# The first batch's feed-forward loads and the signs of w1, moved behind the fourth group's stack

## The diff under test

In SyncE's program of the first batch the two halves of w1, and b1, wo, bo and b2, are issued after the stacks of groups 2 and 3 and the load of the next batch's context, and no longer before them. In VectorE's first pass the signs of w1, the two signals behind them and the wait for the other loads stand after `take_odd(n, 1)`, and no longer after `take_v(n, 4, ...)`. The instructions are the same.

```diff
             load_x(1, xn, x_loaded)
             stack(1)
+            stack(2)
+            sp.wait_ge(v_ready, NV)
+            load_ctx(1)
+            stack(3)
             sp.wait_ge(alpha_ready, 2)
             for half in range(2):
                 sp.dma_start(w1t_raw[half], w1_t[:, half, :]).then_inc(w1t_loaded, 16)
...
             sp.dma_start(wo[:], wo_t).then_inc(ffn_loaded, 16)
             sp.dma_start(bo_s[:], bo_row).then_inc(ffn_loaded, 16)
             sp.dma_start(b2_s[:], b2_row).then_inc(ffn_loaded, 16)
-            stack(2)
-            sp.wait_ge(v_ready, NV)
-            load_ctx(1)
-            stack(3)
...
                 take_v(n, 4, bank[1], p)
-                if first:
-                    dve.wait_ge(w1t_loaded, 32)
-                    for half in range(2):
-                        signs(w1t_raw[half], w1_sign[:, half, :], stage[:])
-                    nc.vector.memset(row_max[:], 0.0).then_inc(xn2_free, 16)
-                    nc.vector.memset(dve_idle, 0.0).then_inc(signs_ready, 1)
-                    dve.wait_ge(ffn_loaded, 64)
-                else:
+                if not first:
                     check_sums(p, 1)
...
                 if first:
                     k_low(n + 1, 0, bank[0])
                 take_odd(n, 1)
-                if not first:
+                if first:
+                    dve.wait_ge(w1t_loaded, 32)
+                    for half in range(2):
+                        signs(w1t_raw[half], w1_sign[:, half, :], stage[:])
+                    nc.vector.memset(row_max[:], 0.0).then_inc(xn2_free, 16)
+                    nc.vector.memset(dve_idle, 0.0).then_inc(signs_ready, 1)
+                    dve.wait_ge(ffn_loaded, 64)
+                else:
                     add_b2(p)
                 if not last:
                     q_low(n + 1, 0, bank[1])
```

## What the kernel has to compute

```python
def reference(x, ctx, mask, Wq, bq, Wk, bk, Wv, bv, Wo, bo, w1, b1, w2, b2):
    # x (8, 512, 256), ctx (8, 1024, 256), mask (8, 512, 1024), 16 heads of 16 channels
    n = layernorm(x)
    q, k, v = heads(n @ Wq.T + bq), heads(ctx @ Wk.T + bk), heads(ctx @ Wv.T + bv)
    attn = softmax(q @ k.T * 0.25 + mask)
    x = x + merge(attn @ v) @ Wo.T + bo
    h = gelu(layernorm(x) @ binarize(w1).T + b1)      # w1 (1024, 256)
    return x + h @ binarize(w2).T + b2                # w2 (256, 1024)

def binarize(w):
    return mean(abs(w), axis=1, keepdims=True) * sign(w)
```

## The kernel as it stood

| what | value |
|---|---|
| time, median of 3 runs | 747.88 us (747.7 to 752.57) |
| the profiled execution's own time | 750.35 us |
| span of the profile | 748.6 us |
| TensorE busy (PE) | 731.0 us, 98% |
| ScalarE busy (ACT) | 597.8 us, 80% |
| VectorE busy (DVE) | 467.4 us, 62% |
| the six feed-forward loads on SyncE's queue | 36.37 to 40.50 us |
| the four sign operations of w1 on VectorE | 0.68, 1.22, 0.69, 1.23 us; from 44.67 to 48.60 us |
| granted clock of TensorE at 45 to 60, 60 to 70, 70 to 80, 80 to 90 us | 1.00, 0.93, 0.90, 1.00 |
| 16 copies of one stack | 128 KB (k) and 64 KB (q) each |

### Its profile

One profiled execution on the slowest core, in us unless ns is written; L12 is line 12 of the kernel. 1 busy time (PEld: TensorE's weight loads), 2 busy tenths in 40 slices (PEclk: granted clock), 3 DMA queues, 4 the chain that ended last, 5 costly groups with the idle time before them and its releaser, 6 DMA issues.

```text
span 748.6 us, 16443 instructions
## 1 busy us (share of the span) xinstructions
PE 731.0 (98%) x6106; PEld 350.6 (47%) x6106; DVE 467.4 (62%) x936; ACT 597.8 (80%) x679; POOL 16.9 (2%) x21
## 2 busy tenths in 40 slices
PE   9998999999999999999999999999999999999996
PEld 6532343374334733356333653337433473333485
DVE  4551486467854687447775478646785468655876
ACT  3597798968998599985999679896899869999963
POOL 0000000000000000000000000000000000000000
PEclk9999999999999999999999999999999999999998
DMA  8995498335981378623894238923597037871001
GB/s 270 162 222 132 108 206 156 95 57 148 183 176 33 51 189 184 131 56 82 167 188 124 48 123 172 153 92 56 140 199 165 1 55 185 173 178 57 1 1 60
DMA packets 42195, 93.23 MB, mean 125 GB/s; under 512 B 10928, under 2 KB 23728, under 8 KB 38832
## 3 DMA queue, kind: packets, MB, share of 16 engines
q1 hardware_dynamic: 42032, 92.52, 56.6%
q10 hardware_dynamic: 128, 0.26, 0.3%
HBM read 38.21 MB, written 4.19 MB: 57 GB/s over the span
## 4 chain that ended last, share of the span: by engine, by line
issue 95%; PE 3%; DVE 1%; POOL 0%; POOLq 0%
PE slot L405 1%; PE bank L427 1%; PE slot L427 1%; POOL rstd L289 0%; DVE ctx_s L947 0%; DVE ctx_s L1099 0%; DVE ctx_s L1110 0%; POOLq L291 0%; PE bank L358 0%; POOLq L289 0%; DVE flag L1297 0%; POOL minus_half L284 0%; DVE small L1295 0%; POOLq L1391 0%
## 5 line engine op out<-in xcount | busy, mean ns | idle before, releaser
L791 ACT ACTIVATE probs<-slot 128x1024 f32<-128x1024 f32 x512 | 483.3, 1030 | 48.1 <-PE slot L381 45.5
L392 PE MATMUL bank<-probs,v_aug 128*32 128x512 f32 x2048 | 255.1, 598 | 0.1
L381 PE MATMUL slot<-q_stack,k_stack 64*128 64x512 f32 x1024 | 178.9, 438 | 6.9 <-ACT probs L791 5.1
L381 PEld LDWEIGHTS slot<-q_stack,k_stack 64*128 64x128 f32 x1024 | 82.8, 184 | 161.4 <-ACT probs L791 131.5
L392 PEld LDWEIGHTS bank<-probs,v_aug 128*32 128x32 f32 x2048 | 55.6, 109 | 96.9 <-issue 73.5
L405 PE MATMUL slot<-x_parts,w_sign 128*128 128x512 f32 x256 | 72.1, 414 | 0.0
L341 PE MATMUL bank<-wv,ctx_s 128*32 128x256 f32 x1024 | 67.6, 383 | 0.0
L802 ACT ACTIVATE hf<-slot,b_s,alpha 128x512 f32<-128x512 f32 x48 | 36.6, 776 | 30.7 <-DVE h_parts L1083 28.3
L405 PEld LDWEIGHTS slot<-x_parts,w_sign 128*128 128x128 f32 x256 | 45.8, 188 | 14.6 <-issue 7.4
L416 PEld LDWEIGHTS slot<-w_sign,h_parts 128*128 128x128 f32 x384 | 50.1, 188 | 4.9 <-DVE h_parts L1083 2.2
L416 PE MATMUL slot<-w_sign,h_parts 128*128 128x256 f32 x384 | 52.0, 283 | 0.0
(11 more groups left out here) (130 smaller groups left out, 592.4 us busy)
## 6 DMA issues: line engine op xcount, KB each, us to landing
k_stack<-k_split SPq DMA_DIRECT2D x200, 128.0 KB, 4.7
q_stack<-q_split SPq DMA_DIRECT2D x252, 64.0 KB, 2.8
stage<-in_mask SPq DMA_DIRECT2D x16, 512.0 KB, 4.6
xnT<-in_mask SPq DMA_DIRECT2D x16, 512.0 KB, 5.7
ctx_s<-in_ctx_t SPq DMA_DIRECT2D x7, 1024.0 KB, 5.1
k_stack<-k_split SPq DMA_DIRECT2D x112, 64.0 KB, 2.3
xn<-in_x SPq DMA_DIRECT2D x9, 512.0 KB, 3.6
y<-in_x SPq DMA_DIRECT2D x7, 512.0 KB, 4.7
```

The costliest lines, as they stand in the source:

```text
L381: done = nc.tensor.matmul(slot_of(e, last)[:, a * S:(a + 1) * S], k_stack[ROWS * a:ROWS * (a + 1), p, kc * P:(kc + 1) * P], q_stack[ROWS * ...
L392: last = nc.tensor.matmul(bank[g % 2][32 * h:32 * h + 32, :], v_aug[:, kc, g % 2, (g // 2) * GH + h, :], probs[:, e % 8, (h % 2) * S:(h % ...
L791: nc.scalar.activation(probs[:, e % 8, :], slot_of(e, last)[:], ACT.Exp, scale=SCALE).then_inc(exp_done, 1)
```

## A guess before measuring

TensorE, busy for 98% of the span, was taken as the bound. The wait of 1.50 us, 1.2 on the projection and 0.6 on the values made 3.3 us, near 2.6 with the signs' cost: 745.3 us, range 744.2 to 747.8.

## Measured

Run time stayed within half a per cent, down by 0.31%.

| | median | lowest to highest | runs |
|---|---|---|---|
| before | 748.94 us | 747.00 to 752.57 | 14 |
| changed | 746.75 us | 746.12 to 749.03 | 14 |

The ratio is 0.9969 with a 95% interval of 0.9956 to 0.9983: 2.2 us less by the medians, 3.1 us per thousand. On another occasion (12 runs beside 23 of before) it was 746.74 against 749.41 us, ratio 0.9968 (0.9953 to 0.9984). The spread shrank as well: 13 of the 14 changed runs lie between 746.12 and 747.09.

A forecast was written before the change was run, and what follows sets the result against it.

The forecast's parts named there:

- ScalarE's 1.50 us and TensorE's 2.15 us hang on the stack behind the loads: First batch, 64.6 us: ScalarE waits 1.50 us for the last stack copy, out at 64.19 us; TensorE therefore stands 2.15 us.
- This is the only part of the first batch where both engines stop for the stacks: First batch: ScalarE and TensorE were said to stop together for the stacks only at 64.6 us.
- A stop of about 0.65 us keeps the clock up, and 1.2 us on the projection and 0.6 us on the values come back: Behind TensorE's stop: if the shorter stop keeps the clock up, the gain is 3.3 us in all; if not, 1.5.
- The signs of w1 fit ahead of q's low part, or cost a few tenths: VectorE's signs end near 71.3 us, TensorE needs q's low part at about 72.2; they may cost a few tenths.
- the strongest way to slower: w1 lands 4 us later, q's low part and the next projection slip some 3 us, time about 749.5 us.
- The stacks are complete some 4 us earlier: First batch, loads issued last: stacks complete some 4 us earlier, so ScalarE's wait of 1.50 us goes.
- The gain is near 2.6 us and nothing gives it back: Whole kernel: gain near 2.6 us, kept because TensorE is busy for 98% of the span.

## Afterwards

### Why the prediction was right

The main cause of the measured outcome: with the six feed-forward loads out of the way, the last copy of the fourth group's stack leaves SyncE's queue at 58.99 us and not at 64.19, ScalarE no longer waits for it (1.50 us before) ahead of the next batch's k, TensorE's stop shrinks from 2.15 to 0.55 us, and its clock no longer falls to 1.2 GHz behind it, which had cost another 1.75 us on 24 matmul records. A kernel that held SyncE's queue for 5.14 us at the same place, with eight loads of 0.5 KB each, waited 2.41 us again, showed the fall of the clock again and took 749.87 us, against 746.75 for the changed kernel and 748.94 and 748.36 for the kernel before. The same shows across the runs: 36 of 58 runs of before had a mean clock of 0.995 or less, as in the profiled execution with one fall, and 3 of the 26 changed runs. That these falls lie at the same place in runs without a profile is argued and not shown, but SyncE's program is the same in both kernels up to the second group's stack, out at 35 us, so falls ahead of that should be as frequent in both.

Point by point:

- *ScalarE's 1.50 us and TensorE's 2.15 us hang on the stack behind the loads.* Right, and shown by that kernel. Moving only VectorE's signs brought nothing (749.58 us against 748.36 of before).
- *This is the only part of the first batch where both engines stop for the stacks.* Wrong, without harm to the sum: ahead of the first scores, at 28.62 us, TensorE waits 1.39 us for a stack copy and ScalarE 3.64 us for TensorE. The change leaves that place as it is.
- *A stop of about 0.65 us keeps the clock up, and 1.2 us on the projection and 0.6 us on the values come back.* Right in the profile: the stop was 0.55 us, the clock 1.00, the projection 1.90 instead of 3.08 us and the values 1.07 instead of 1.64. The Trainium skill, "TensorE: Matmul & The Clock Gate", Part 1, states that the gate sets the rate by how busy TensorE has been recently; the traces agree in that the clock fell behind stops of 1.89, 2.15, 2.53 and 3.06 us and didn't behind 0.55, 0.99, 1.37 and 1.71.
- *The signs of w1 fit ahead of q's low part, or cost a few tenths.* They fit: q's low part was done 0.5 us before TensorE asked for it. How narrow this is was seen with w1 issued 3.6 us later: VectorE waited 1.77 us for it, TensorE 1.22 us for VectorE, and the kernel took 748.39 us with a lowest time of 747.87. So what the prediction named as the strongest way to slower, a late w1 that holds up q's low part, exists, but it did not occur in the change, and it cost 1.22 us with the clock up and not some 3 us with a falling clock.
- *The stacks are complete some 4 us earlier.* This step was too large. The last copy's issue starts 5.2 us earlier (58.4 and not 63.6 us), but it lands 4.3 us after that, where before it landed after 2.3. So the last stack is complete at 62.7 us and not at 65.9, 3.2 us earlier; set against the first exponential, which started 0.54 us earlier, that is 2.7 us, and 2.0 us in a second profile of the changed kernel. What the DMA engines still had to move goes with it: their busy share was 0.99 from 55 to 60 us and 0.94 from 60 to 62. With only bo and b2 moved behind the stacks, the last copy's issue started 2.2 us earlier than before, and it landed no earlier (4.9 us later, at 66.3), at a busy share of 0.97 to 1.06. The step did no harm, because 1.5 us was all that was needed in the profile. But reckoned that way, by the time of the issues alone, it would have been enough to move the four small loads (2.7 us of issues), and it wasn't: the median was 748.11 us.
- *The gain is near 2.6 us and nothing gives it back.* Measured 2.2 us (748.94 to 746.75) and, a second time, 2.7 us. The two profiles show 3.28 us at the place itself. That is more than the medians, because the profiled execution of before was one of the later ones (750.35 us against a median of 748.94): the landing of the stacks differs from execution to execution, as two kernels with the same program on SyncE show (last copy out at 64.19 and at 62.60 us), and the single times differ with the clock. In one set of 35 runs the kernel before took 746.59 us at a mean clock of 0.998 and 753.22 at 0.993. The fastest runs of before were 0.9 and 1.2 us above those of the changed kernel. The prediction took one execution's wait for every execution's; its "few tenths" for the signs are 0.7 us in its sum (3.3 less 2.6), and they stood in for the wrong thing. That the gain came out near 2.6 is in part luck. The time itself was forecast as 745.3 us and measured 1.45 us above that: 1.06 us of it is the starting value, 747.88 us from three runs where 14 runs gave 748.94.

What stays open: how much of a late landing is due to issue and how much to backlog when both press. Each came last in some kernel, and no run separated them within one. Also open is what held the three changed runs with a low clock (749.03 us at 0.994, 748.63 and 748.44 at 0.995). The stop ahead of the first scores, 1.71 us in the changed profile, is a candidate, since behind a stop of 1.89 us at that place another kernel's clock fell and the 32 matmuls took 3.61 instead of 1.93 us, but no profile caught it in a changed run. Nor is it shown that the falls differ from run to run because of the landings alone: no run separated the length of a stop from what else may decide whether the clock falls behind it.

### What to carry to other kernels

Loads that nothing needs for a while can cost in two ways when they stand ahead of copies that an engine waits for: by the time of their issues on the queue, whatever they move, and by the work that they leave in the DMA engines. Read both, the end of the issues and the busy share of the DMA engines up to the landing, before you count how much earlier something will be there; and leave a margin for landings that differ from run to run, or the gain may come only in some of them.

A wait of TensorE's that is followed by a fall of the clock costs more than its own line shows (here 1.60 us of stop and 1.75 us of slow matmuls behind it). The second part did not grow with the stop: against the same matmuls in the changed kernel it was 1.7 us behind a stop of 1.89 us, 1.75 behind 2.15, 1.5 behind 2.53 and 1.7 behind 3.06. So look at the mean time of the matmuls behind a stop, not only at the stop. And where a kernel's times spread by 6 us, one profile is one draw: compare lowest, median and clock of many runs before you take a wait from it as the price.

### What the runs showed of the hardware

- Eight issues cost SyncE's queue the same for 0.5 KB as for 128 KB each: the eight pieces of b1 took 5.14 us, 0.64 each, and the eight k copies of 128 KB behind them 5.15 us in the same profile. Single issues vary: the one of b1 whole (4 KB) held the queue for 1.25 us in the kernel before and for 0.43 in the changed one.
- The time from issue to landing was 2.4 us in the median for the pieces of 0.5 KB. The last 64 KB q copy of the fourth stack took 2.3 us in the kernel before, and 4.9 us in the kernel with bo and b2 late, whose DMA engines were busy all through. The Trainium skill, "DMA: Bandwidth & Descriptors", Queues, rings and completion order, states that each DMA engine consumes a queue's descriptors in ring order; the longer landings behind copies still under way agree with that.
- Ahead of the first scores the clock fell behind a stop of 1.89 us in one kernel (0.82, 0.50 and 0.82 in the three stretches from 28 to 34 us) and stayed at 1.00 behind one of 1.71 us in another. The Trainium skill, "TensorE: Matmul & The Clock Gate", Part 1, says that the number of slow matmuls at the start of a kernel differs from run to run of the same kernel; in this case the mean clock over a whole execution of the kernel before differs from run to run too, from 0.998 (746.59 us) to 0.993 (753.22 us).
